# A state-space mixer with routed experts: decay folded into the selection matrices, exponentials over two banks, tiles finished in pairs

## The chip, the core and the metric

One core of one Trainium2 chip runs the whole kernel. The metric is device time in microseconds (us) from one launch, fp32 data, 8192 tokens of 128 features. TensorE (PE) multiplies matrices, VectorE (DVE) and ScalarE (ACT) do elementwise work, GpSimd (POOL) does elementwise work and issues indirect DMAs, SyncE (SP) issues the other DMAs. Each engine runs its own instruction stream in order, and the streams wait for one another on semaphores.

## The reference, cut to what matters

```python
x = L0_attn_x                                     # 8 x 1024 x 128
mod = (silu(c) @ wmod).reshape(8, 6, 1, -1)       # sa, ca, ga, sb, cb, gb; ga, gb clamped away from 0
h = layernorm(x) * (1 + ca) + sa
lifted = tanh(relu(h @ Wl1 + bl1) @ Wl2 + bl2)
xt = relu(concat([h, lifted]) @ Wf1 + bf1) @ Wf2 + bf2
Bm = xt @ W2 + b2; Cm = xt @ W3 + b3              # 16 states each
delta = softplus(xt @ W1 + b1)
dA = exp(-celu(delta[..., :, None] * A))          # celu(z) = z if z > 0 else expm1(z)
h_new = dA * state_init + xt[..., None] * (delta[..., :, None] * Bm[..., None, :])
x = x + ga * einsum('bln,bldn->bld', Cm, h_new)   # the kernel calls this x x1
h = layernorm(x) * (1 + cb) + sb
# routed experts: idx = argmax(h @ Wr + br), gate = softmax at idx
# y = gelu(h @ W1[idx] + b1[idx]) @ W2[idx] + b2[idx]
x = x + gb * gate * y
```

The decay `dA` is the large part: 128 features by 16 states for every token.

## The kernel before, in words

The work has two parts. The first walks over 16 chunks of 512 tokens (features in the partitions, tokens in the columns). The second walks over 72 tiles of 128 tokens that the first has sorted by expert into the DRAM table `rows`.

**The chunk part.** For a chunk, a chain of small products (`turn`, `z1` to `z5`, `zc`, `zb`) makes `xt`, `delta`, `crep` (the C values, repeated) and `cb`. The decay is then worked in four steps k = 0 to 3. In a step, `reps` (L719) spreads `delta` to 128 partitions (16 states by 8 features) with a selection matrix, in four products of 32 rows each that run side by side in four row groups of the array and land in the four PSUM banks `ps_d`. For each bank ScalarE's `exp_1` (L573) computes exp(min(A,0)·delta) into `u`, and VectorE's `arg` (L987) adds max(A,0)·delta. ScalarE's `exp_2` (L582) computes exp(1 − ...) for two banks at once. GpSimd's `weighed` (L1218) multiplies two banks by `crep`, and TensorE's `summed` (L731) adds over the states into `ps_o`. The banks of step k are free for `reps` of step k + 1 when all four `arg` of step k are done (L723). After the four steps come `first_term` and `turn_o`, `residual` (L1001, adds x in PSUM), `x1` (L588, ScalarE copies the sum to the output row), `stats_2`, `moments_2` and `newton` (layer norm), `normed2` (L1037), `turn_h2`, `h2`, `back_h2`, `logits`, the routing steps (`largest` to `choice`, `ranks`, `gate_rows`, `place_1` to `place_3`), and `send` (L1224), which scatters the rows to DRAM with four indirect DMAs on GpSimd's queue.

**Order.** Each step has a number, its slot, in the tables at L91 to L117. A chunk takes 16 slots, and `pipeline` (L128) sorts the steps of all chunks in flight by slot. The slots say nothing of time on the chip, only in which order each engine meets its steps. Chunks 3 to 12 run in a hardware loop with two chunks a turn, the others are written out. PSUM is full: `ps_0`, `ps_1`, four `ps_d`, `ps_o`, `ps_x`.

**The tile part.** A tile has 4 slots. SyncE loads 128 rows of `rows` into `xs`. VectorE's `fetch` (L1177) copies the expert's first-layer weights (`w1s`, 644 columns with the biases) and its second-layer weights (`w2s`, 512 columns) into one of four places, at slot −9, so about three tiles ahead. TensorE does `turn`, `first` (L803) and `second` (L813), ScalarE the copy and four GELUs, VectorE three additions and products of 128 columns (`finish_1` to `finish_3`, L1190), and GpSimd stores the tile with an indirect DMA. Tiles 6 to 65 run in a hardware loop of 12 tiles a turn. At the start of a turn every engine that picks a place by a register loads 12 of them (`picker`, L426): VectorE for the expert, SyncE for the row.

```python
def reps(k):
    ...
        e.wait_ge(arg_ready, NG * c.n + NQ * k)
    ...
    for qd in range(NQ):
        rows_of = slice(32 * qd, 32 * qd + 32)
        e.matmul(ps_d[qd][:, :], sel[rows_of, k, :], delta[rows_of, c.q, :],
                 start=True, stop=True).then_inc(rep_ready, 1)
```

## Time and profile before

| | us |
|---|---|
| median of 3 runs | 730.86 (729.38 to 731.84) |
| the profiled execution's own time | 732.61 |
| its span, first to last instruction | 730.8 |
| PE busy | 546.3 (75%) |
| DVE busy | 523.8 (72%) |
| ACT busy | 500.7 (69%) |
| POOL busy | 447.8 (61%) |
| start up to the first decay step, about | 62 |
| chunks, up to about | 565 |
| tiles, from about 565 | 166 |

The profiled execution ran 1.8 us outside the first and last instruction. No engine is busy throughout, so the busy shares alone don't say what bounds the kernel. The mean granted TensorE clock is 0.83 of full speed (2.4 GHz), which is a mix of stretches at full and at half speed.

### The profile page before, as it was taken

The numbers are of one execution on the slowest core, as the hardware profiler recorded it, in microseconds if no ns is written. First come the engines' busy times: TensorE is split into PE (matmuls) and PEld (weight loads), VectorE is DVE, ScalarE is ACT, GpSimd is POOL, SyncE is SP. The second block draws the span as 40 slices with busy tenths as digits, with TensorE's granted clock in tenths as the row PEclk, the third lists the DMA queues.
The fourth block names the chain that finished last, engine by engine and source line by source line (L and its number), as shares of the span: only waits on it lengthen the run. The fifth ranks groups of instructions, "written<-read, shape, count | busy, mean of one in ns | idle before, by whom it ended". The sixth has DMA issues, their size and how long they took to land.

```text
span 730.8 us, 12506 instructions
## 1 busy us (share of the span) xinstructions
PE 546.3 (75%) x3252; PEld 309.9 (42%) x3252; DVE 523.8 (72%) x1555; ACT 500.7 (69%) x997; POOL 447.8 (61%) x268
## 2 busy tenths in 40 slices
PE   1766567596796886976978879766463699999993
PEld 1422122233233333433333333322223698999993
DVE  2454697978787878688778787777846466786683
ACT  1235777888888889789789798884620566666662
POOL 0001666577968778679688687686844155665563
PEclk9766797797887978978879779786665799999997
DMA  8910000000100101101001011010012454534440
GB/s 264 360 39 1 0 0 1 0 35 10 44 13 32 43 0 43 43 0 43 22 22 43 0 43 43 1 44 12 33 44 76 127 140 125 143 107 139 116 122 3
DMA packets 25310, 43.48 MB, mean 59 GB/s; under 512 B 5677, under 2 KB 17712, under 8 KB 25153
## 3 DMA queue, kind: packets, MB, share of 16 engines
q1 hardware_dynamic: 18880, 26.32, 12.3%
q0 software_dynamic: 6400, 16.82, 6.4%
q8 instruction: 12, 0.20, 0.1%
q14 instruction: 18, 0.14, 0.1%
HBM read 24.74 MB, written 18.91 MB: 60 GB/s over the span
## 4 chain that ended last, share of the span: by engine, by line
PE 54%; DVE 17%; ACT 13%; issue 10%; DMA 2%; POOL 2%; SPq 1%; DVEq 1%; ACTq 0%; POOLq 0%
PE ps_d L728 9%; PE ps L809 8%; DVE u L991 8%; PE ps_o L736 5%; ACT u L579 5%; PE ps L693 4%; PE ps_d L819 3%; PE ps L694 3%; PE ps_o L712 3%; PE ps L679 2%; ACT u L586 2%; PE ps L698 2%; PE ps_o L819 2%; PE ps_x L819 2%; PE ps L702 2%
## 5 line engine op out<-in xcount | busy, mean ns | idle before, releaser
L1220 POOL TENSOR_TENSOR u<-u,crep 128x1024 f32<-128x1024 f32 x128 | 299.4, 2361 | 174.6 <-ACT u L586 174.3
L991 DVE SCALAR_TENSOR_TENSOR u<-ps_d,a_pos,u 128x512 f32<-128x512 f32 x256 | 181.3, 742 | 29.7 <-ACT u L579 29.2
L579 ACT ACTIVATE u<-ps_d,a_neg 128x512 f32<-128x512 f32 x256 | 161.9, 691 | 14.5 <-PE ps_d L728 11.2
L728 PE MATMUL ps_d<-delta,consts 32*128 32x512 f32 x512 | 99.0, 852 | 71.1 <-DVE u L991 71.1
L586 ACT ACTIVATE u<-u 128x1024 f32<-128x1024 f32 x128 | 133.7, 1058 | 20.0 <-DVE u L991 20.0
L1240 POOL DMA_INDIRECT out_dram<-u x72 | 84.6, 1175 | 72.5 <-DVE u L1204 45.9
L639 ACT ACTIVATE u<-ps,x_in 128x128 f32<-128x128 f32 x288 | 82.2, 368 | 50.2 <-PE ps L809 47.6
L809 PE MATMUL ps<-u,x_in 128*128 128x128 f32 x576 | 77.6, 278 | 7.8 <-issue 6.5
L1231 POOL DMA_INDIRECT rows<-row,slot x64 | 63.6, 994 | 27.8 <-issue 16.5
L809 PEld LDWEIGHTS ps<-u,x_in 128*128 128x128 f32 x576 | 71.3, 195 | 8.9 <-issue 7.3
L728 PEld LDWEIGHTS ps_d<-delta,consts 32*128 32x128 f32 x512 | 25.8, 237 | 105.0 <-DVE u L991 96.0
L736 PE MATMUL ps_o<-u,hsel 128*32 128x512 f32 x512 | 60.4, 613 | 1.1 <-POOL u L1220 1.1
L1182 DVE COPY x_in<-ffn 128x644 f32 x72 | 35.7, 496 | 12.9 <-DVE u L1194 2.9
L819 PE MATMUL ps_d<-x_in,u 128*128 128x128 f32 x288 | 38.1, 275 | 0.3 <-ACT u L639 0.3
L1204 DVE TENSOR_TENSOR u<-u 128x128 f32<-128x128 f32 x72 | 21.1, 293 | 23.1 <-issue 20.8
L693 PE MATMUL ps<-h1t,wf 128*128 128x512 f32 x32 | 31.6, 1090 | 6.7 <-DVE base L878 3.7
L819 PEld LDWEIGHTS ps_d<-x_in,u 128*128 128x128 f32 x288 | 35.0, 192 | 0.5 <-ACT u L639 0.5
L736 PEld LDWEIGHTS ps_o<-u,hsel 128*32 128x32 f32 x512 | 15.5, 112 | 45.1 <-issue 27.9
L776 PE MATMUL ps<-base,row 128*128 128x32 f32 x32 | 10.2, 410 | 31.3 <-DVE oh L1083 31.3
L975 DVE SCALAR_TENSOR_TENSOR cb<-ps_o,smalls,crep 128x512 f32<-128x512 f32 x16 | 12.0, 749 | 28.7 <-PE ps_o L712 28.7
L632 ACT ACTIVATE u<-ps_d 128x128 f32<-128x128 f32 x72 | 21.1, 293 | 14.9 <-PE ps_d L801 14.9
L1186 DVE COPY x_in<-ffn 128x512 f32 x72 | 30.3, 421 | 0.0
(168 smaller groups left out, 948.3 us busy)
## 6 DMA issues: line engine op xcount, KB each, us to landing
u<-rows SPq DMA_DIRECT2D x72, 192.5 KB, 2.5
ffn<-ffn_W_dram SPq DMA_DIRECT2D x2, 2048.0 KB, 20.3
x_in<-x_dram SPq DMA_DIRECT2D x1, 3584.0 KB, 15.1
rows<-pad SPq DMA_DIRECT2D x8, 192.5 KB, 4.8
out_dram<-u POOLq DMA_INDIRECT x72, 2.8
rows<-row,slot POOLq DMA_INDIRECT x64, 2.8
consts<-consts_dram SPq DMA_DIRECT2D x1, 760.0 KB, 4.9
x_in<-x_dram SPq DMA_DIRECT2D x2, 256.0 KB, 4.3
```

What stands on the lines that cost most here:

```text
L579: e.activation(u[:, k, qd, :], ps_d[i % NQ][:, :], ACT.Exp, scale=a_neg[:, NK * qd + k:NK * qd + k + 1]).then_inc(e_ready, 1)
L586: e.activation(two, two, ACT.Exp, scale=-1.0, bias=1.0).then_inc(g_ready, 1)
L639: ins = e.activation(hid[:, t.q % 2, f, :], (ps_0, ps_1)[t.q % 2][:, f * P:(f + 1) * P], ACT.Gelu, bias=w1s[:, t.q % 4, F + f:F + f + 1])
L693: e.matmul(ps_1[:, :], wf1[:, 0, :], h1t[:, :], start=True, stop=False)
L728: e.matmul(ps_d[qd][:, :], sel[rows_of, k, :], delta[rows_of, c.q, :], start=True, stop=True).then_inc(rep_ready, 1)
L736: ins = e.matmul(ps_o[32 * qd:32 * qd + 32, :], hsel[:, NK * qd + k, :], u[:, k, qd, :], start=(k == 0), stop=(k == NK - 1))
L809: ins = e.matmul((ps_0, ps_1)[t.q % 2][:, f * P:(f + 1) * P], w1s[:, t.q % 4, f * P:(f + 1) * P], xst[:, t.q % 2, :], start=True, stop=True)
L819: ins = e.matmul(y_banks[t.q % 4][:, 0:D], hid[:, t.q % 2, f, :], w2s[:, t.q % 4, f, :], start=(f == 0), stop=(f == FC - 1))
L991: e.scalar_tensor_tensor(out=u[:, k, qd, :], in0=ps_d[i % NQ][:, :], scalar=a_pos[:, g:g + 1], in1=u[:, k, qd, :], op0=ALU.mult, op1=ALU.a ...
L1220: e.tensor_tensor(u[:, k, q0:q1, :], u[:, k, q0:q1, :], crep[:, c.q, :].unsqueeze(1).broadcast_to([P, q1 - q0, CH]), ALU.mult)\
L1231: e.indirect_dma_start(rows, bass.IndirectOffsetOnAxis(ap=slot[:, c.q, j:j + 1], axis=0), row[:, c.q, j, :], None, bounds_check=last_row, ...
L1240: e.indirect_dma_start(out, bass.IndirectOffsetOnAxis(ap=xs[:, t.q, ROW - 1:ROW].bitcast(U32), axis=0), ys[:, t.q, :], None, bounds_check= ...
```

## The change

- **Decay folded in.** The selection matrix `sel` is now a tile of its own in SBUF: it is loaded with A (a new input `decay`, 128 x 512 fp32) and multiplied once by the 0/1 selection. The product gives A·delta directly. Ahead of each set of four products stand four new bf16 products (ones by 1/32) into the same banks, which add 1.
- **Two banks at once.** The four banks are one tensor. `exp_1` takes two banks, 1024 columns, with bias −1. `arg` takes two banks, max(min(u, 1), 1 + A·delta). Each is issued 8 times a chunk and no longer 16 times.
- **x1.** `residual` writes the sum from PSUM straight to the output row. ScalarE's `x1` is gone. `stats_2` and `normed2` read the row in SBUF, no longer PSUM. The wait for the row's former DMAs (`sent`) moves to `residual`.
- **Tiles.** The two weight copies of `fetch` become one of 1156 columns into one of six places, at slot −13. The three finishing operations run once for two tiles, over 256 columns. Two tiles share a y bank, and three banks are used. The loop starts at tile 8.
- **Slots.** All tables are new. Notably `send` goes from between the chunks' `weighed` to between the fifth and the sixth of them, `summed` 2 and 3 go behind `zc` and `z1`, `tanh_in` goes ahead of the `arg` of k = 1, and `turn_h2` goes ahead of `zb`.

```diff
...
-W1C = F + FC + D
+B1 = 2 * F
+B2 = B1 + FC
+WC = B2 + D
+WRING = 6
...
 TENSOR_SLOTS = dict(
-    reps=(1.31, 3.18, 8.04, 10.76), summed=(17.44, 17.72, 17.73, 17.74), turn=-34.04, z1=-29.77, z2=-24.33, z3=-21.18,
-    z4=-19.28, z5=-15.09, zb=11.27, zc=-13.45, s=13.45, turn_h2=27.49, back_h2=29.16, logits=39.69, ranks=41.23,
-    turn_o=20.88)
+    reps=(-1.05, 6.06, 7.71, 9.58), summed=(17.06, 17.86, 21.24, 21.25), turn=-33.94, z1=-30.08, z2=-25.22, z3=-22.28,
+    z4=-21.27, z5=-18.3, zb=10.32, zc=-14.12, s=13.25, turn_h2=25.78, back_h2=27.87, logits=39.35, ranks=40.63,
+    turn_o=22.26)
 SCALAR_SLOTS = dict(
-    exp_1=(1.18, 4, 4.01, 4.02, 4.88, 4.89, 6.07, 6.97, 9.6, 9.61, 10.38, 10.39, 11.89, 12.27, 12.58, 14.04),
-    exp_2=(4.29, 5.95, 7.05, 7.06, 11.18, 11.79, 14.45, 15.65), h1=-30.21, a1=-27.77, tanh_1=-23.88, tanh_2=-21.39,
-    tanh_3=-20.81, a3=-19.38, x_trans=-17.38, softplus_1=-15.8, softplus_2=-15.59, c_rep=-11.61, x1=22.55,
-    ln_var2=26.82, rstd2=26.94, h2=29.89, probs=39.1)
+    exp_1=(1.34, 2.54, 5.82, 5.83, 9.91, 9.98, 12.47, 12.58), exp_2=(5.19, 5.2, 6.97, 8.67, 10.54, 11.8, 14.28,
+    16.57), h1=-31.02, a1=-27.62, tanh_1=-25.07, tanh_2=-23.96, tanh_3=-21.88, a3=-18.13, x_trans=-16.49,
+    softplus_1=-15.21, softplus_2=-15.14, c_rep=-12.91, ln_var2=27.33, rstd2=27.37, h2=30.27, probs=41.79)
 VECTOR_SLOTS = dict(
-    arg=(3.6, 4.91, 5.01, 5.02, 5.41, 5.42, 7.24, 7.25, 8.81, 9.84, 10.29, 10.3, 11.88, 11.89, 15.28, 15.29),
-    norm2=(24.35, 24.36, 26.59, 26.84, 26.85), normed=-34.49, cols_copy=-29.87, tanh_in=-25.52, softplus_in=-15.07,
-    softplus_out=-12.44, dx=-11.59, cb=11.9, second_term=15.49, first_term=21.16, residual=21.23, normed2=27.8,
-    rows_h2=30.23, largest=39.4, compare=39.89, score=40.19, best=40.47, choice=41.07, denominator=40.56, gate=42.08,
-    gate_rows=42.48, tokens=33.15, place_1=43.42, place_2=42.65, place_3=44.01)
+    arg=(4.37, 4.38, 6.31, 6.32, 10.55, 10.56, 12.58, 14.61), norm2=(22.67, 24.91, 27.28, 27.29, 27.3), normed=-34.88,
+    cols_copy=-30.15, tanh_in=-26.04, softplus_in=-16.54, softplus_out=-13.27, dx=-13.19, cb=13.53, second_term=15.58,
+    first_term=20.94, residual=21.88, normed2=27.82, rows_h2=29.7, largest=38.57, compare=38.61, score=38.96,
+    best=39.92, choice=42.4, denominator=39.32, gate=42.04, gate_rows=43.03, tokens=35.42, place_1=43.29,
+    place_2=43.06, place_3=43.39)
...
 POOL_SLOTS = dict(
-    weighed=(10.04, 12.94, 13.69, 13.7, 13.71, 22.48, 22.49, 24.3), send=57.89)
+    weighed=(12.73, 12.74, 12.75, 12.76, 12.95, 15.56, 21.07, 22.98), send=45.64)
...
-        sel = consts[:, C_SEL:C_SEL + NK * P].rearrange("p (k m) -> p k m", k=NK)
+        sel = sb("sel", [P, NK * P])
+        ones_ch = sb("ones_ch", [P, CH], BF16)
+        thirty2nd = sb("thirty2nd", [P, P], BF16)
+        minus_1 = sb("minus_1", [P, 1])
...
         ps_1 = ps("ps_1")
-        ps_d = [ps("ps_d0"), ps("ps_d1"), ps("ps_d2"), ps("ps_d3")]
+        ps_all = ctx.enter_context(nc.psum_tensor("ps_all", [P, NQ * CH], F32))
+        ps_d = [ps_all[:, i * CH:(i + 1) * CH] for i in range(NQ)]
...
-        TILES = dict(total=NT, slots=TILE_SLOTS, ring=RING, loop_from=6, rounds=(NT - 9) // RING,
+        TILES = dict(total=NT, slots=TILE_SLOTS, ring=RING, loop_from=8, rounds=(NT - 9) // RING,
...
-        y_banks = (ps_o, ps_x, ps_d[3], ps_d[2])
+        N_W = 14
+        y_banks = (ps_o, ps_x, ps_d[3])
+
+        def y_bank(t):
+
+            return y_banks[t.q // 2 % 3]
...
+        def two_banks(half):
+
+            return ps_all[:, 2 * half * CH:2 * (half + 1) * CH].rearrange("p (q c) -> p q c", q=2)
...
             load(consts[:, :], a["consts"])
+            load(sel[:, :], a["decay"])
...
-                def exp_1(i):
-
-                    k, qd = i // NQ, i % NQ
-                    e.wait_ge(rep_ready, NG * c.n + i + 1)
-                    if qd == 0 and c.has(1):
+                def exp_1(k, half):
+
+                    e.wait_ge(rep_ready, NG * c.n + NQ * k + 2 * half + 2)
+                    if half == 0 and c.has(1):
                         e.wait_ge(n_summed, NK * (c.n - 1) + k + 1)
-                    e.activation(u[:, k, qd, :], ps_d[i % NQ][:, :], ACT.Exp,
-                                 scale=a_neg[:, NK * qd + k:NK * qd + k + 1]).then_inc(e_ready, 1)
+                    e.activation(u[:, k, 2 * half:2 * half + 2, :], two_banks(half), ACT.Exp, bias=minus_1[:, :])\
+                        .then_inc(e_ready, 1)
 
                 def exp_2(k, half):
 
-                    e.wait_ge(arg_ready, NG * c.n + NQ * k + 2 * half + 2)
+                    e.wait_ge(arg_ready, HALVES * c.n + 2 * k + half + 1)
                     two = u[:, k, 2 * half:2 * half + 2, :]
                     e.activation(two, two, ACT.Exp, scale=-1.0, bias=1.0).then_inc(g_ready, 1)
-
-                def x1():
-                    e.wait_ge(x1_here, c.n + 1)
-                    if c.has(2):
-                        e.wait_ge(sent[c.q], 16 * J * c.round)
-                    e.activation(row[:, c.q, :, D:2 * D], ps_x[:, :].rearrange("p (j d) -> p j d", d=D), ACT.Copy)\
-                        .then_inc(x1_ready, 1)
...
-                        e.wait_ge(arg_ready, NG * c.n + NQ * k)
+                        e.wait_ge(arg_ready, HALVES * c.n + 2 * k)
                     else:
                         e.wait_ge(gb_here, 2)
                     for qd in range(NQ):
                         rows_of = slice(32 * qd, 32 * qd + 32)
-                        e.matmul(ps_d[qd][:, :], sel[rows_of, k, :], delta[rows_of, c.q, :],
-                                 start=True, stop=True).then_inc(rep_ready, 1)
+                        e.matmul(ps_d[qd], thirty2nd[rows_of, :], ones_ch[rows_of, :], start=True, stop=False)
+                    for qd in range(NQ):
+                        rows_of = slice(32 * qd, 32 * qd + 32)
+                        e.matmul(ps_d[qd], sel[rows_of, k * P:(k + 1) * P], delta[rows_of, c.q, :],
+                                 start=False, stop=True).then_inc(rep_ready, 1)
...
                 def second():
                     e.wait_ge(hid_ready, t.n + 1)
-                    e.wait_ge(w2s_ready, t.n + 1)
-                    if t.has(4):
-                        e.wait_ge(v_y, 2 * t.n - 7)
+                    if t.has(6):
+                        e.wait_ge(v_y, t.n - 5 - t.q % 2)
+                    at = t.q % 2 * D
                     for f in range(FC):
-                        ins = e.matmul(y_banks[t.q % 4][:, 0:D], hid[:, t.q % 2, f, :], w2s[:, t.q % 4, f, :],
+                        ins = e.matmul(y_bank(t)[:, at:at + D], hid[:, t.q % 2, f, :],
+                                       ws[:, t.q % WRING, F + f * D:F + (f + 1) * D],
                                        start=(f == 0), stop=(f == FC - 1))
                     ins.then_inc(y_psum, 1)
...
-                e.tensor_scalar(a_neg[:, :], a_r, 0.0, None, ALU.min)
-                e.tensor_scalar(a_pos[:, :], a_r, 0.0, None, ALU.max)
+                e.tensor_tensor(sel[:, :], sel[:, :], consts[:, C_SEL:C_SEL + NK * P], ALU.mult)
+                e.memset(ones_ch[:, :], 1.0)
+                e.memset(thirty2nd[:, :], 1.0 / 32)
+                e.memset(minus_1[:, :], -1.0)
...
-                def arg(i):
-                    k, qd = i // NQ, i % NQ
-                    g = NK * qd + k
-                    e.wait_ge(e_ready, NG * c.n + i + 1)
-                    e.scalar_tensor_tensor(out=u[:, k, qd, :], in0=ps_d[i % NQ][:, :], scalar=a_pos[:, g:g + 1],
-                                           in1=u[:, k, qd, :], op0=ALU.mult, op1=ALU.add).then_inc(arg_ready, 1)
+                def arg(k, half):
+                    e.wait_ge(e_ready, HALVES * c.n + 2 * k + half + 1)
+                    two = u[:, k, 2 * half:2 * half + 2, :]
+                    e.scalar_tensor_tensor(out=two, in0=two, scalar=1.0, in1=two_banks(half), op0=ALU.min, op1=ALU.max)\
+                        .then_inc(arg_ready, 1)
...
                 def residual():
                     e.wait_ge(o_turned, c.n + 1)
+                    if c.has(2):
+                        e.wait_ge(sent[c.q], 16 * J * c.round)
                     x = (x_in[:, c.n, :] if c.static() else
                          x_in[:, bass.ds(c.n, 1), :].rearrange("p o t -> p (o t)"))
-                    e.tensor_tensor(ps_x[:, :], ps_x[:, :], x, ALU.add).then_inc(x1_here, 1)
+                    e.tensor_tensor(row[:, c.q, :, D:2 * D], ps_x[:, :].rearrange("p (j d) -> p j d", d=D),
...
                 def stats_2():
                     e.wait_ge(x1_ready, c.n + 1)
                     for j in range(J):
-                        ins = e.bn_stats(stats2[:, j, :], ps_x[:, j * D:(j + 1) * D])
+                        ins = e.bn_stats(stats2[:, j, :], row[:, c.q, j, D:2 * D])
...
                     e.wait_ge(rstd2_done, c.n + 1)
                     e.wait_ge(h2_turned, c.n)
                     for j in range(J):
-                        ins = e.tensor_scalar(xn2[:, j, :], ps_x[:, j * D:(j + 1) * D], mv2[:, j, 0:1],
+                        ins = e.tensor_scalar(xn2[:, j, :], row[:, c.q, j, D:2 * D], mv2[:, j, 0:1],
...
-            before, expert_of = picker(e, tile_expert, 3, 3, E - 1)
+            before, expert_of = picker(e, tile_expert, 0, 4, E - 1)
 
             def tile_steps(t):
                 def fetch():
 
                     x = expert_of(t)
-                    if t.has(4):
-                        e.wait_ge(v_y, 2 * t.n - 7)
-                    e.tensor_copy(w1s[:, t.q % 4, :], ffn1[:, bass.ds(x, 1), :].rearrange("p o f -> p (o f)"))\
-                        .then_inc(w1s_ready, 1)
-                    if t.has(4):
-                        e.wait_ge(y_psum, t.n - 3)
-                    e.tensor_copy(w2s[:, t.q % 4, :, :], ffn2[:, bass.ds(x, 1), :, :].rearrange("p o f d -> p (o f) d"))\
-                        .then_inc(w2s_ready, 1)
-
+                    if t.has(WRING):
+                        e.wait_ge(y_psum, t.n - 5)
+                        e.wait_ge(v_y, t.n - 5 - t.q % 2)
+                    e.tensor_copy(ws[:, t.q % WRING, :], ffn[:, bass.ds(x, 1), :].rearrange("p o f -> p (o f)"))\
+                        .then_inc(ws_ready, 1)
+
+                if t.q % 2 == 0:
+                    return [(-13, fetch)]
+                pair = slice(t.q - 1, t.q + 1)
 
                 def finish_1():
                     e.wait_ge(y_psum, t.n + 1)
                     if t.has(RING):
+                        e.wait_ge(stored[t.q - 1], 16 * t.round)
                         e.wait_ge(stored[t.q], 16 * t.round)
-                    e.tensor_tensor(ys[:, t.q, :], y_banks[t.q % 4][:, 0:D], w1s[:, t.q % 4, F + FC:W1C], ALU.add)\
+                    e.tensor_tensor(ys[:, pair, :], y_bank(t)[:, 0:2 * D].rearrange("p (a d) -> p a d", a=2),
+                                    ws[:, (t.q - 1) % WRING:(t.q - 1) % WRING + 2, B2:WC], ALU.add).then_inc(v_y, 1)
+
+                def finish_2():
+                    e.wait_ge(v_y, t.n)
+                    e.tensor_tensor(ys[:, pair, :], ys[:, pair, :], xs[:, pair, 2 * D:3 * D], ALU.mult)\
                         .then_inc(v_y, 1)
 
-                def finish_2():
-                    e.wait_ge(v_y, 2 * t.n + 1)
-                    e.tensor_tensor(ys[:, t.q, :], ys[:, t.q, :], xs[:, t.q, 2 * D:3 * D], ALU.mult)\
-                        .then_inc(v_y, 1)
-
                 def finish_3():
-                    e.wait_ge(v_y, 2 * t.n + 2)
-                    e.tensor_tensor(ys[:, t.q, :], ys[:, t.q, :], xs[:, t.q, D:2 * D], ALU.add).then_inc(y_ready, 1)
-
-                return [(-9, fetch), (6.8, finish_1), (7.4, finish_2), (8, finish_3)]
+                    e.wait_ge(v_y, t.n + 1)
+                    e.tensor_tensor(ys[:, pair, :], ys[:, pair, :], xs[:, pair, D:2 * D], ALU.add)\
+                        .then_inc(y_ready, 2)
+
+                return [(-13, fetch), (6.8, finish_1), (7, finish_2), (7.2, finish_3)]
...
```

## Rows read from the trace of the kernel before

**Rows 1.** Busy us in PE, PEld, DVE, ACT, POOL, then PEclk, DMA share, GB/s.

```profile
160.00:450.00 290.00, 236.09 (x1255) 98.89 (x1252) 229.11 (x622) 249.99 (x392) 226.53 (x121) 0.82 0.07 27
```

**Rows 2.** Chain that ended last, two chunks: start us, us, what.

```profile
271.21 1.07 PE ps_d L728 x8
...
301.64 3.57 PE ps_o L736 x32
...
313.10 2.17 PE ps_d L728 x8
...
318.94 2.09 PE ps_d L728 x8
...
329.22 1.05 PE ps_d L728 x5
```

**Rows 3.** Groups by line and form; columns as in the page's part 5.

```profile
L991 DVE SCALAR_TENSOR_TENSOR u<-ps_d,a_pos,u 128x512 f32<-128x512 f32 x256 | 181.3, 742 | 29.7 <-ACT u L579 29.2
L579 ACT ACTIVATE u<-ps_d,a_neg 128x512 f32<-128x512 f32 x256 | 161.9, 691 | 14.5 <-PE ps_d L728 11.2 <-PE ps_o L736 2.2
L586 ACT ACTIVATE u<-u 128x1024 f32<-128x1024 f32 x128 | 133.7, 1058 | 20.0 <-DVE u L991 20.0
...
L1231 POOL DMA_INDIRECT rows<-row,slot x64 | 63.6, 994 | 27.8 <-issue 16.5 <-DVE slot L1128 11.0
...
L935 DVE TENSOR_SCALAR xn<-x_in,moments 128x128 f32<-128x128 f32 x24 | 6.7, 340 | 0.1
...
L1041 DVE TENSOR_SCALAR xn<-ps_x,mv,rstd_t 128x128 f32<-128x128 f32 x64 | 21.9, 404 | 0.0
...
L782 PE MATMUL ps<-oh,tri 128*128 128x8 bf16 x64 | 7.0, 174 | 0.0
...
L854 DVE TENSOR_TENSOR mod_r<-row 128x1024 f32<-128x1024 f32 x1 | 1.2, 1215 | 0.0
```

**Rows 4.** Timeline, four VectorE additions in a row: start us, us, what.

```profile
80.47 2.73 DVE L991 SCALAR_TENSOR_TENSOR u<-ps_d,a_pos,u 128x512 f32<-128x512 f32 x4 [2.10 <-ACT u L579]
```

**Rows 5.** Stages of 3 us across one chunk's clock change; columns as Rows 1.

```profile
315.00:318.00 3.00, 1.18 (x20) 0.91 (x16) 2.00 (x5) 2.71 (x5) 2.95 (x2) 0.50 0.00 0
...
321.00:324.00 3.00, 3.00 (x9) 1.37 (x6) 1.94 (x4) 2.04 (x5) 3.00 (x2) 0.71 0.00 0
```

**Rows 6.** Timeline where VectorE and GpSimd both work in SBUF.

```profile
318.81 0.86 DVE L1100 TENSOR_SCALAR row<-mod_r,gate 128x128 f32 x4
...
319.67 4.66 POOL L1220 TENSOR_TENSOR u<-u,crep 128x1024 f32<-128x1024 f32 x2 [1.72 <-ACT u L586]
...
492.48 5.07 DVE L1100 TENSOR_SCALAR row<-mod_r,gate 128x128 f32<-128x128 f32 x4
...
492.82 4.65 POOL L1220 TENSOR_TENSOR u<-u,crep 128x1024 f32<-128x1024 f32 x2 [0.85 <-ACT u L586]
```

**Rows 7.** Timeline around the end of one turn of the tile loop.

```profile
639.91 0.29 DVE L1204 TENSOR_TENSOR u<-u 128x128 f32<-128x128 f32 x1 [4.24 <-issue]
...
640.54 0.50 DVE L1182 COPY x_in<-ffn 128x644 f32 x1
...
641.14 1.13 PE L809 MATMUL ps<-u,x_in 128*128 128x128 f32 x8 [1.63 <-issue]
```

**Rows 8.** Chain: two neighbouring tiles, and the first one's place a turn later.

```profile
642.27 0.89 PE ps_o L819 x8
...
644.17 0.89 PE ps_x L819 x8
...
666.79 0.89 PE ps_o L819 x8
```

**Rows 9.** Timeline, last chunk.

```profile
544.23 0.70 DVE L1005 TENSOR_TENSOR ps_x<-ps_x,x_in 128x512 f32<-128x512 f32 x1 [0.75 <-PE ps_x L745]
...
546.76 0.60 ACT L592 ACTIVATE row<-ps_x 128x512 f32<-128x512 f32 x1 [9.56 <-DMA rows<-row,slot]
```

**Rows 10.** Chain at the start.

```profile
6.91 5.75 DMA br<-br_dram
```

83 lines of the change are left out of this document (39 added, 44 removed).

## The prediction

> **What bounds the kernel now.** I read the busy time by stage first. In the repeating part of the chunk loop the engines are busy for 81%, 79%, 86% and 78% of the time (PE, DVE, ACT, POOL: 236.1, 229.1, 250.0 and 226.5 of 290 us) [rows 1]. None is full, so a shorter instruction is worth nothing by itself. What counts is the ring of waits, and I read it in the chain of waits over two chunks. The same step comes back after 329.22 − 271.21 = 58.0 us, so a chunk takes 29.0 us [rows 2]. From the last `reps` (318.94) the chain stays on TensorE for 16 us: z3, zb, turns, z4, s, z5, `reps` of the next chunk, four `summed` (3.57 us) and z1. Then it passes to ScalarE and VectorE for the decay steps until `reps` of k = 2 (313.10) and k = 3 (318.94).
>
> That second leg has holes in TensorE's work, and the clock shows them: from 315 to 318 TensorE is busy 1.18 us and granted 0.50, which is the 1.2 GHz level, and it comes back to the 2.4 GHz level only during 321 to 324, when TensorE is busy all the time [rows 5]. The same group of products takes 1.07 us at the high level and 2.09 to 2.17 at the low one [rows 2].
>
> In the tile part I read the chain at one tile. Neighbouring tiles are 1.90 us apart, all of it TensorE, but a turn of 12 tiles takes 666.79 − 642.27 = 24.52 us instead of 22.7 [rows 8]. The timeline at the turn's end tells why: VectorE stands still for 4.24 us while it loads its registers, then finishes a tile, then copies the next weights at 640.54, and TensorE starts at 641.14 after 1.63 us of idleness [rows 7]. So VectorE's stall, and not TensorE, is late there.
>
> **The change part by part, against the profiled execution's 732.6 us.** It lies 1.75 us over the median of the runs, and I take that off at the end.
>
> *Pairs on ScalarE and VectorE.* An `exp_1` keeps ScalarE for 161.9 / 256 = 0.63 us in the mean and takes 0.69 alone [rows 3]. Four `arg` in a row take 2.73, 0.68 each [rows 4]. `exp_2` over 1024 columns takes 1.06 alone, and one VectorE operation over 1024 columns 1.2 [rows 3]. The new `exp_1` reads PSUM, so I take 1.1, and 1.2 for `arg`. Saved per pair are 2 x 0.63 − 1.1 = 0.16 and 2 x 0.68 − 1.2 = 0.16, which is 1.3 us of ScalarE and as much of VectorE in a chunk. `x1` takes off another 0.60 [rows 9]. On the path it is different: a step needed 0.69 + 4 x 0.68 = 3.4 us from `reps` to the last `arg`, and now 1.1 + 2 x 1.2 = 3.5. The pairs free the engines and shorten no step.
>
> *The products that add 1.* They stand behind the wait for `arg`, so they are on the path. The trace has no bf16 product of 512 columns. An fp32 product leaves two records (8 for a group of four) and a bf16 one a single record (64 for 64 products of `ranks`) [rows 2, 3]. That bounds a group between nothing, if it hides in the first weights' loading, and half of 1.07 at the high clock, half of 2.1 at the low one. It isn't below nothing by itself; what it could do through the clock is a rival below. I take the middle, 0.25 and 0.5, since nothing in the rows is nearer to either end. Two of the four groups lie in the slow stretch.
>
> *One chunk by the new order.* I wrote down each engine's order from the slots and placed the steps one after another with the durations above, from the end of `h2` as time 0. Before, `reps` of k = 0 starts at 3.3, k = 2 at 15.8, k = 3 at 21.6, and z4 ends at 28.7. With the change: z5 and `turn` change places, k = 0 starts at about 3.2. `summed` 2 and 3 now come after z1, which helps a1 by 0.5, but a1 is not what is late. k = 1 starts at 9.75 as before. `first_term`, `residual` and `tanh_in` stand ahead of both `arg` of k = 1, which end at 15.7. k = 2 starts at 15.75, no change. From k = 2 to k = 3: 2.1 + 0.5 + 3.5 = 6.1 at the low clock against 5.84 before, +0.3. From k = 3 to z4 only the added 0.5 comes on the path: z3, zb, `turn_h2` and z4 are the same set. Back to the start the new order saves 0.1 to 0.4, since `h2` is done before z4. Sum: +0.3 + 0.5 − 0.1 to 0.4 = +0.4 to +0.7 by the middle price, −0.2 if the new products cost nothing. I take +0.3, for 12 of the 16 chunks: +3.6 us.
>
> *Moved: `send`.* Its four DMAs keep GpSimd for about 4 x (0.99 + 0.26) = 5 us, with 16.5 us of issuing gaps over 64 of them [rows 3]. They stood ahead of the first `weighed` of a chunk; now k2's second half and both of k3 are behind them. By my placing, the last `weighed` ends at about 7.2 and `summed` 3 asks for it at 8.9, so nothing new is late, with 1.7 us of cover; without it each us is a us of the chunk. In the last chunk it helps: ScalarE's `x1` waits, in the end for the DMAs of an earlier `send`. That `send` now stands ahead of k3, where GpSimd would wait for `exp_2` anyway. The sum was there at 544.23 + 0.70 = 544.9 and `x1` began at 546.76 [rows 9], so some 2 us go: −2.
>
> *`residual` to SBUF.* The wait for `sent` comes on VectorE, with `tanh_in` and the next `arg` behind it. In the loop these DMAs are a chunk earlier than before and long landed. Cost 0.
>
> *`normed2` from SBUF.* Four took 0.34 each from PSUM (21.9 / 64) and `normed` from SBUF 0.28 (6.7 / 24) [rows 3]: −0.25 in a chunk, off the path.
>
> *Start.* One more load of 256 KB ahead of the last small one, whose landing of 5.75 us is on the path [rows 10]; I put 1 us, from nothing to 2. To multiply `sel` takes half of the 1.2 us of the 1024 columns [rows 3]. Together +1.5. VectorE is on the chain in the first chunks and its pairs give about that back: 0 together.
>
> *Tiles.* `fetch` is a tile further ahead, 1.9 us, and the pair's operations need fewer VectorE instructions. The stall of 4.24 us stays, but the weights of one more tile are there. The 1.8 us that a turn loses should go, five times: −9. Next would be TensorE itself, at 1.90 a tile. The tail costs +1: two stores behind the last pair.
>
> Sum: 732.6 + 3.6 − 2 − 9 + 1 = 726.2. Less 1.75, 724.5; I say 725.
>
> **A rule that speaks against the change.** VectorE and GpSimd get in each other's way in SBUF: four `gate_rows`, SBUF to SBUF, took 0.86 us where GpSimd waited for them, and 5.07 where its multiplication had begun at 492.82 [rows 6]. `arg` and today's `normed2` read PSUM and show nothing of the kind. The change makes `normed2` such an operation. The Trainium skill says it too (SBUF — State Buffer, SBUF: two separate sides): a VectorE instruction that uses both SBUF ports and a GpSimd one hold the shared ports exclusively, whichever starts first. By that rule `normed2` could wait for a whole `weighed`; the trace agrees in kind.
>
> **The rivals.**
> 1. *The clock* (faster). If the added products and the shifted holes keep TensorE at 2.4 GHz longer, `reps` 2 and 3, z3 and zb lose their surplus: 1.1 + 1.0 + 1 to 2 us. For it: already every second chunk shows one of these groups at the high level. Against: the new order leaves about as little work between `logits` and k = 3. Some 2 us in 12 chunks: 725 − 24 = 701.
> 2. *VectorE's block* (slower). `gate_rows` and `normed2` sit between `arg` of k = 2 and of k = 3, and GpSimd starts k2 there. A `weighed` takes 4.65 / 2 = 2.3 us [rows 6], so waiting costs up to 2 x 2.3 us a chunk. Ahead of `turn_h2` there are about 2.5 us of cover at the low clock; beyond that it is paid. With 1 to 1.5 us in 14 chunks, or the same from the new products and `send`: 725 + 17 = 742. It decides as soon as VectorE enters `gate_rows` after the start of a `weighed`, as at 492.48.
> 3. *The tile gap stays* (the change doesn't do what it says). If the stall is paid elsewhere, because `finish_1` waits first, the −9 are lost: 734.
>
> **How the numbers follow.** The forecast (the loop within about 0.4 us a chunk, the tile gap gone) has 0.40, with an own range of 716 to 731. The clock has 0.25, the block 0.23, the tile gap 0.12. A measurement of this kernel tells 0.3%, 2.2 us, from no change. Faster: 0.34 + 0.25 = 0.59. Within: 0.06 + 0.04 + 0.01 = 0.11. Slower: 0.08 + 0.22 = 0.30. The range from 704 to 744 leaves out the outer parts of the clock's case and of the block's, some 2 in 10.
>
> **What would show it.** Right: turns of 22.7 to 22.9 us in the tile part and no idle TensorE at its `first`; 8 `exp_1` at 1.1 and 8 `arg` at 1.2 a chunk; 29.0 to 29.7 us between chunks, with the low clock still around k = 3; no ScalarE wait for DMAs in the last chunk. Wrong: `normed2` or `gate_rows` of over 1 us (rival 2), a granted clock well over 0.82 in the loop (rival 1), or `reps` that take over 0.3 us more at the high clock.

## The result, and the profile after

| | before | after |
|---|---|---|
| median | 730.12 us (729.03 to 731.84, 4 runs) | 736.88 us (735.45 to 738.45, 4 runs) |
| ratio | 1 | 1.0098, interval 1.0074 to 1.0122 |
| span of the profiled execution | 730.8 us | 734.2 us |
| mean granted clock | 0.826 | 0.807 |

The change makes the kernel 1% slower. The forecast was 725 us and faster; the median is inside the range of 704 to 744, on the other side of no change. The same stage as [rows 1], of the kernel after (busy us of PE, PEld, DVE, ACT, POOL, then the granted clock, DMA share, GB/s):

```profile
160.00:450.00 290.00, 231.79 (x1322) 102.01 (x1320) 221.20 (x515) 221.25 (x285) 216.06 (x113) 0.77 0.07 25
```

Every engine is less busy than in [rows 1], ScalarE by 29 us, and yet fewer chunks pass. The groups that answer to [rows 3], of after (busy us, mean ns, idle time before them and what ended it):

```profile
L997 DVE SCALAR_TENSOR_TENSOR u<-u,ps_all 128x1024 f32<-128x1024 f32 x128 | 151.4, 1214 | 25.4 <-ACT u L587 25.2
L587 ACT ACTIVATE u<-ps_all,minus 128x1024 f32<-128x1024 f32 x128 | 135.4, 1110 | 41.5 <-PE ps_all L732 38.1 <-PE ps_o L740 3.3
...
L1109 DVE TENSOR_SCALAR row<-mod_r,gate 128x128 f32 x40 | 29.6, 804 | 0.0
L1050 DVE TENSOR_SCALAR xn<-row,mv,rstd_t 128x128 f32<-128x128 f32 x64 | 21.1, 392 | 0.0
```

The pairs cost what I took (1.1 and 1.2 us). What is new is `gate_rows`: 804 ns in the mean for the 40 of the loop's turns. The same group of the kernel before:

```profile
L1100 DVE TENSOR_SCALAR row<-mod_r,gate 128x128 f32 x40 | 8.6, 280 | 0.0
```

Where the time went can be read at `first_term`, once a chunk. Timelines of before, then of after, chunks 0, 2 and 13:

```profile
101.04 0.74 DVE L998 SCALAR_TENSOR_TENSOR o<-ps_o,mod_t,y 128x512 f32<-128x512 f32 x1
...
161.90 0.74 DVE L998 SCALAR_TENSOR_TENSOR o<-ps_o,mod_t,y 128x512 f32<-128x512 f32 x1
...
480.86 0.74 DVE L998 SCALAR_TENSOR_TENSOR o<-ps_o,mod_t,y 128x512 f32<-128x512 f32 x1
```

```profile
91.89 0.75 DVE L1004 SCALAR_TENSOR_TENSOR o<-ps_o,mod_t,y 128x512 f32<-128x512 f32 x1 [0.56 <-PE ps_o L740]
...
158.37 0.75 DVE L1004 SCALAR_TENSOR_TENSOR o<-ps_o,mod_t,y 128x512 f32<-128x512 f32 x1 [2.17 <-PE ps_o L740]
...
495.92 0.75 DVE L1004 SCALAR_TENSOR_TENSOR o<-ps_o,mod_t,y 128x512 f32<-128x512 f32 x1 [0.21 <-PE ps_o L740]
```

The period of a chunk is, here and below, the time from chunk 2 to chunk 13 over 11: (480.86 − 161.90) / 11 = 29.0 us before, (495.92 − 158.37) / 11 = 30.7 after. The ledger of the two traces: start up to chunk 2 −3.5, chunks 2 to 13 +18.6, the last two chunks −5.2, from there to the first tile −0.6, tiles −7.6, behind the last product +1.7. That is +3.4, the difference of the spans. The medians differ by 6.8, because the profiled execution of before (732.61 us) lay 2.5 us above this median, and that of after (736.33 us) 0.6 below its own.

The place inside a chunk is in the timeline of after. `gate_rows` (x4 in one line: its four instructions) starts in a gap between two `weighed`, and the next `weighed` starts 0.25 us later:

```profile
323.80 2.96 DVE L1109 TENSOR_SCALAR row<-mod_r,gate 128x128 f32 x4
...
324.05 2.44 POOL L1231 TENSOR_TENSOR u<-u,crep 128x1024 f32<-128x1024 f32 x1 [1.48 <-ACT u L594]
...
327.04 0.16 DVE L1124 TENSOR_TENSOR base<-base,ps 128x8 f32<-128x8 f32 x1
...
327.34 2.05 PE L694 MATMUL ps<-h1t,wf 128*128 128x512 f32 x2 [1.08 <-DVE base L1124]
```

The chain of waits of after runs through just these (start us, us, what):

```profile
323.88 0.56 DVE row L1109 x3
324.45 2.04 issue
326.49 0.27 DVE row L1109
...
327.04 0.17 DVE base L1124
```

The records of the four in that chunk (ns least, median and most, first and last start):

```profile
L1109 DVE TENSOR_SCALAR row<-mod_r,gate x4: 274/284/2377, 323.8 to 326.5; 128x128 f32 x4
```

One of the four takes 2377 ns, the others 274 to 286. The chain draws it as 2.04 us of "issue". It is the third: it starts at 324.19, behind the start of `weighed` at 324.05, and ends at 326.57, just behind the end of `weighed` (324.05 + 2.44 = 326.49). The fourth starts at 326.49 and takes its usual 0.27. Undisturbed, the four start 0.20 us apart, so the last one starts 0.59 us behind the first; a `weighed` that comes later than that meets none of them. Behind `gate_rows` on VectorE stands `place_1` (L1124), which reads the bank `ps_1` that `z3` (L694) is about to overwrite; so `z3` waits for it, with TensorE idle for 1.08 us. The stages of 3 us around it (columns as above):

```profile
315.00:318.00 3.00, 0.93 (x13) 0.84 (x16) 2.97 (x4) 2.50 (x4) 1.93 (x2) 1.00 0.00 0
318.00:321.00 3.00, 3.00 (x26) 1.37 (x27) 1.84 (x16) 2.03 (x4) 3.00 (x2) 0.50 0.00 0
321.00:324.00 3.00, 0.27 (x12) 0.18 (x13) 2.47 (x4) 3.00 (x5) 1.57 (x1) 0.50 0.00 0
324.00:327.00 3.00, 2.26 (x12) 0.60 (x12) 2.97 (x7) 1.90 (x4) 2.44 (x1) 0.50 0.00 0
327.00:330.00 3.00, 2.66 (x3) 1.17 (x4) 3.00 (x11) 1.52 (x2) 1.46 (x2) 0.50 0.04 14
330.00:333.00 3.00, 3.00 (x10) 1.63 (x9) 0.99 (x4) 1.79 (x3) 2.39 (x3) 0.73 0.47 175
```

The two stages with the least work on TensorE, 0.93 and 0.27 us, lie ahead of the collision: there it waits for `arg`, as before. What the collision adds is the idle 1.08 us up to 327.34. But the 1.2 GHz level (0.50) now lasts from 318 to beyond 330, where before it was back between 321 and 324 [rows 5]. `z3` is two products, each with two records. The first ran at the low level in both kernels (2.05 us in after, 2.00 before); the second tells the levels apart. Timelines of after, then of before:

```profile
329.18 1.91 PE L695 MATMUL ps<-th,wf_neg 128*128 128x512 f32 x2
```

```profile
322.80 1.02 PE L694 MATMUL ps<-th,wf_neg 128*128 128x512 f32 x2
```

### The profile page after: what moved, and what is told of

Same layout as the page of the kernel before. It is cut to its first block, busy times and chain, and to the rows that moved or that the text cites. A ratio compares the mean times of both kernels' runs of the same rounds, so it can differ in the third digit from the quotient of the medians.

```text
span 734.2 us, 12260 instructions
## 1 busy us (share of the span) xinstructions
PE 562.3 (77%) x3508; PEld 325.4 (44%) x3508; DVE 508.8 (69%) x1249; ACT 477.7 (65%) x853; POOL 448.2 (61%) x268
## 4 chain that ended last, share of the span: by engine, by line
PE 63%; DVE 16%; issue 9%; ACT 5%; POOL 4%; DMA 1%; SPq 1%; DVEq 0%; ACTq 0%; POOLq 0%
PE ps L813 9%; PE ps_o L740 8%; PE ps_all L732 8%; DVE u L997 7%; PE ps L694 4%; PE ps L695 3%; ACT u L587 3%; PE ps_o L823 3%; PE ps_x L823 3%; PE ps_all L823 3%; DVE row L1109 3%; PE ps_all L729 3%; PE ps L707 2%; PE ps L699 2%; PE ps L680 2%
## 5 line engine op out<-in xcount | busy, mean ns | idle before, releaser
L997 DVE SCALAR_TENSOR_TENSOR u<-u,ps_all 128x1024 f32<-128x1024 f32 x128 | 151.4, 1214 | 25.4 <-ACT u L587 25.2
L587 ACT ACTIVATE u<-ps_all,minus 128x1024 f32<-128x1024 f32 x128 | 135.4, 1110 | 41.5 <-PE ps_all L732 38.1
L729 PE MATMUL ps_all<-ones_ch,thirty2nd 32*128 32x512 bf16 x256 | 31.2, 477 | 85.1 <-DVE u L997 85.1
L732 PE MATMUL ps_all<-delta,sel 32*128 32x512 f32 x512 | 94.5, 823 | 0.0
L1192 DVE COPY x_in<-ffn 128x1156 f32 x72 | 55.2, 768 | 10.0 <-DVE u L1204 6.3
L694 PE MATMUL ps<-h1t,wf 128*128 128x512 f32 x32 | 31.6, 1089 | 18.8 <-DVE base L1124 13.1
L1109 DVE TENSOR_SCALAR row<-mod_r,gate 128x128 f32 (+1 forms) x64 | 43.2, 739 | 0.0
L559 ACT ACTIVATE a<-ps,bf_all 128x512 f32<-128x512 f32 x16 | 11.0, 687 | 41.1 <-PE ps L695 34.9
L732 PEld LDWEIGHTS ps_all<-delta,sel 32*128 32x128 f32 x512 | 32.7, 241 | 2.8
L633 ACT ACTIVATE u<-ps_all 128x128 f32<-128x128 f32 x72 | 21.0, 292 | 16.0 <-PE ps_all L805 15.7
L805 PE MATMUL ps_all<-consts,u 128*128 128x128 f32 x72 | 20.3, 281 | 12.7 <-DMA u<-rows 12.7
```

Of the source, the lines that this page charges most:

```text
L587: e.activation(u[:, k, 2 * half:2 * half + 2, :], two_banks(half), ACT.Exp, bias=minus_1[:, :])\
L732: e.matmul(ps_d[qd], sel[rows_of, k * P:(k + 1) * P], delta[rows_of, c.q, :], start=False, stop=True).then_inc(rep_ready, 1)
L997: e.scalar_tensor_tensor(out=two, in0=two, scalar=1.0, in1=two_banks(half), op0=ALU.min, op1=ALU.max)\
L1109: ins = e.tensor_scalar(row[:, c.q, j, 2 * D:3 * D], mod_r[:, bass.ds(c.round, 1), :].rearrange("p o d -> p (o d)"), gate[:, j:j + 1], Non ...
```

## The experiments

My theory after this comparison was rival 2, at another place than I had put it: VectorE's `gate_rows` and GpSimd's `weighed` collide, and `z3` pays through `place_1`. The rivals were the added products, `send`'s new place, and the slots themselves. Each kernel was timed in three rounds beside the kernel before; the times are medians, with their range.

### The place of gate_rows

**gate_behind_normed2.** One number of after:

```diff
-    best=39.92, choice=42.4, denominator=39.32, gate=42.04, gate_rows=43.03, tokens=35.42, place_1=43.29,
+    best=39.92, choice=42.4, denominator=39.32, gate=42.04, gate_rows=43.95, tokens=35.42, place_1=43.29,
```

> The changed kernel with one slot moved: gate_rows on VectorE goes behind place_1, place_2, place_3 and normed2. Theory 1 (the block): in the changed kernel gate_rows stands still for 2 us under a weighed of GpSimd, and place_1, for which z3 on TensorE waits, is behind it. Then z3 starts where reps of k = 3 ends, a chunk goes from 30.7 us to 29.2 to 29.8, and the time from 736.9 to about 717 to 724. Theory 2 (the added bf16 products lengthen the path and the low clock): a chunk stays at 30.7 and the time at 735 to 738.

Measured: 717.72 us (712.63 to 719.12), ratio 0.980 (0.9758 to 0.9843). The period is 29.2 us, `gate_rows` takes 275 ns. The expectation of theory 1 came in, the collision is gone and the kernel beats both. But `send` now waits on GpSimd for `gate_rows`, and `weighed` stands behind `send`. The waits of this kernel over the whole span (us, times, longest):

```profile
POOL rows L1242 <- DVE row L1109: 49.4, 15, 12.6
PEld ps_o L740 <- POOL u L1231: 40.6, 21, 4.5
```

**gate_between.** The same number at 43.5, behind the three `place` steps and ahead of `normed2`.

```diff
-    best=39.92, choice=42.4, denominator=39.32, gate=42.04, gate_rows=43.03, tokens=35.42, place_1=43.29,
+    best=39.92, choice=42.4, denominator=39.32, gate=42.04, gate_rows=43.5, tokens=35.42, place_1=43.29,
```

> The kernel after with one number changed: `gate_rows` in slot 43.5, behind `place_2`, `place_1` and `place_3` and ahead of `normed2`, not behind `normed2` (43.95, as in gate_behind_normed2, 717.72 us). Theory: what the slots of the change cost is VectorE's block by one `weighed` of GpSimd (4.7 us), and its price is set by what waits behind the blocked instruction. In the kernel after that is `place_1`, for which `z3` waits; behind the places nothing waits for `gate_rows` but `send` and `normed2`. With `gate_rows` at 43.5, `z3` is free of it as in gate_behind_normed2, and `send` gets its row 1 to 2 us earlier than there (where GpSimd waited 2.6 us for it, 10 times). If the block stays away from the four short instructions: 28.3 to 29.2 us a chunk, 705 to 718 us. Rival: the four instructions now meet the next `weighed`, one of them waits 2 to 4 us, and `normed2` behind it, for which TensorE's `turn_h2` waits: 29.5 to 31 us a chunk, 722 to 738 us.

Measured: 711.38 us (710.61 to 713.33), ratio 0.9729 (0.9687 to 0.9771), period 28.4 us. The waits are smaller, as expected:

```profile
POOL rows L1242 <- DVE row L1109: 37.2, 15, 11.2
PEld ps_o L740 <- POOL u L1231: 24.0, 19, 3.3
```

The theory's time came in, but its condition did not: `gate_rows` is still blocked, 555 ns in the mean for the 40 of the loop. Its first instruction now starts under a `weighed` that is already running, and takes 1.4 us. A block stays, shorter than before, and it has nobody behind it for whom `z3` waits. The chunk is 2.3 us shorter than in after; how much of that is the free `place_1` and how much the shorter block wasn't separated.

**gate_on_scalar.** The collision itself taken away: the four multiplications on ScalarE, at 43.03 of its list.

```diff
@@ block.scalar
+                def gate_rows():
+                    e.wait_ge(gate_ready, c.n + 1)
+                    if c.has(2):
+                        e.wait_ge(sent[c.q], 16 * J * c.round)
+                    for j in range(J):
+                        ins = e.activation(row[:, c.q, j, 2 * D:3 * D],
+                                           mod_r[:, bass.ds(c.round, 1), :].rearrange("p o d -> p (o d)"),
+                                           ACT.Copy, scale=gate[:, j:j + 1])
+                    ins.then_inc(gate_rows_ready, 1)
@@ block.vector
                 def gate_():
                     e.wait_ge(denominator_ready, c.n + 1)
+                    e.wait_ge(gate_rows_ready, c.n)
-                def gate_rows():
...
```

> The kernel after with `gate_rows` computed by ScalarE (four multiplications of 128x128 by a column, in slot 43.03 of its list) and no longer by VectorE; everything else and all slots as after. It takes away the collision itself, not its place. Theory (VectorE's and GpSimd's instructions block one another, and that costs the middle of each chunk 1.5 to 2 us): `place_1` no longer stands behind a blocked instruction, `z3` starts as soon as its sum is there, the chunk falls from 30.7 to 28.8 to 29.4 us, 710 to 722 us, less four instructions of 0.2 to 0.3 us on ScalarE, which is busy 221 of 290 us. Rival (the slots themselves, not the block, cost the time: ScalarE or TensorE's order): the period stays at 30.3 to 30.8 us, 733 to 740 us.

Measured: 696.40 us (695.46 to 697.77), ratio 0.9522 (0.9482 to 0.9562). That is 5% under the kernel before, and more than I expected: the period is (457.30 − 156.70) / 11 = 27.3 us. Its stage, its `gate_rows`, and the waits for GpSimd that are left:

```profile
160.00:450.00 290.00, 236.75 (x1472) 106.54 (x1470) 217.14 (x535) 256.03 (x362) 241.06 (x129) 0.86 0.08 30
```

```profile
L622 ACT ACTIVATE row<-mod_r,gate 128x128 f32 x40 | 12.7, 394 | 0.0
```

```profile
PEld ps_o L749 <- POOL u L1231: 17.4, 21, 3.5
ACT crep L572 <- POOL u L1231: 9.0, 11, 1.0
```

The four now take 4 x 0.394 = 1.6 us instead of 4 x 0.804 = 3.2, ScalarE, busy for 221 of the 290 us in after, had the room, and the granted clock in the stage is 0.86 against 0.77.

**before_gate_scalar** and **old_slots_gate_scalar.** Is that edit good by itself, or is it the price of the change's slots? The same edit in the kernel before, and in the kernel with pairs and new tiles but the old slots (below):

```diff
-    ln_var2=26.82, rstd2=26.94, h2=29.89, probs=39.1)
+    ln_var2=26.82, rstd2=26.94, h2=29.89, probs=39.1, gate_rows=42.6)
```

> The kernel before with the same single edit that took the kernel after from 736.9 to 696.4 us: `gate_rows` on ScalarE (slot 42.6 of its list) and no longer on VectorE. Theory (the 40 us of that edit are the price of the block that the change's slots brought): in the kernel before, where the four instructions start ahead of `weighed` and take 281 ns each, there is little to win: VectorE gets 1.1 us a chunk back, ScalarE, with 250 of 290 us busy and 16 exponentials a chunk, gets 1.3 us more. 28.4 to 29.4 us a chunk, 720 to 735 us. Rival (VectorE's list is too full in both kernels, and the edit is worth as much in either): 26.5 to 27.8 us a chunk, 695 to 712 us.

> The kernel with the folded decay, the pairs and the two-tile turns in the old slots of the chunks (pairs_tiles_once, 720.84 us) and `gate_rows` on ScalarE (slot 42.6). It differs from gate_on_scalar (696.4 us) by the chunk's slots and by x1, which stays on ScalarE. Theory A (the change's slots are the better ones once the block is gone): the old slots gain little from the edit, 712 to 722 us, and gate_on_scalar stays 15 us or more ahead. Theory B (the slots are worth nothing in themselves; ScalarE with pairs has the room, and taking the four instructions from VectorE is the gain): 692 to 705 us here too.

Measured:

| kernel | `gate_rows` on VectorE | on ScalarE |
|---|---|---|
| before | 730 to 732 | 732.83 (728.86 to 734.68), ratio 1.0019 (0.9995 to 1.0043) |
| folded decay, pairs and tiles, old slots | 720.84 | 724.84 (722.69 to 725.61), ratio 0.9908 (0.9872 to 0.9943) |
| after | 736.88 | 696.40 |

In the old slots the edit gains nothing or loses 4 us (the second of the two lies 3 us above the upper end of what I expected): the period rises from 29.0 to 29.8 us and from 28.1 to 29.2, and the last two chunks give about as much back. In the new slots the edit gains 40. So what it removes is something that cost little in the old slots. What the new slots are worth without it depends on where `gate_rows` is: with it on ScalarE in both, 724.84 − 696.40 = 28 us, but the old slots are hurt by that edit; with it on VectorE and free in the loop of both (rstd_ahead below), 720.84 − 702.01 = 19 us. The change had the best order of all these kernels, and one collision hid it. The kernels also differ in `x1` (ScalarE, or VectorE's `residual`) and in `send`, so these us are of the slots and `x1` together; `x1` alone was not tried.

**block_in_before.** The opposite test: bring the collision into the kernel before, by a later slot.

```diff
-    gate_rows=42.48, tokens=33.15, place_1=43.42, place_2=42.65, place_3=44.01)
+    gate_rows=42.9, tokens=33.15, place_1=43.42, place_2=42.65, place_3=44.01)
```

> The kernel before with one slot moved: gate_rows goes behind newton, where the weighed of k = 2 has begun or is about to, and ahead of place_1, for which z3 waits. Theory 1 (the block) makes the loss of the changed kernel here too, with nothing folded and nothing paired: gate_rows from 0.86 to 3 us or more for four, z3 late by 1.5 to 2, a chunk from 29.0 to 30.7 or so, the time 745 to 760. If an SBUF operation of VectorE only loses time for another reason that the change brought, 729 to 733.

Measured: 787.44 us (783.52 to 789.84), ratio 1.0739 (1.0702 to 1.0775), period 34.0 us. The theory had the sign, and not the size: 27 us above its range. The timeline shows the same chain, with two `weighed` in a row instead of one:

```profile
311.86 5.06 DVE L1100 TENSOR_SCALAR row<-mod_r,gate 128x128 f32 x4
312.10 4.73 POOL L1220 TENSOR_TENSOR u<-u,crep 128x1024 f32<-128x1024 f32 x2 [1.72 <-ACT u L586]
...
316.84 0.15 DVE L1115 TENSOR_TENSOR base<-base,ps 128x8 f32<-128x8 f32 x1
...
317.14 2.04 PE L693 MATMUL ps<-h1t,wf 128*128 128x512 f32 x2 [3.67 <-DVE base L1115]
```

The third `gate_rows` stands through the first `weighed` and the fourth through the second:

```profile
L1100 DVE TENSOR_SCALAR row<-mod_r,gate x4: 280/1328/2374, 311.9 to 314.5; 128x128 f32 x4
```

Moving four short instructions behind a few other short ones makes the old kernel 7.4% slower. The collision alone can do it.

**rstd_ahead.** What was still open is why the change's slots bring the collision, since `gate_rows` follows the last `arg` of its step directly in both kernels. The timelines of ScalarE tell it. Before:

```profile
318.10 0.31 ACT L597 ACTIVATE lnv<-mv,eps 128x4 f32<-128x4 f32 x1
...
318.55 1.04 ACT L586 ACTIVATE u<-u 128x1024 f32<-128x1024 f32 x1
```

After:

```profile
322.91 1.05 ACT L594 ACTIVATE u<-u 128x1024 f32<-128x1024 f32 x1
323.86 0.29 ACT L598 ACTIVATE lnv<-mv,eps 128x4 f32<-128x4 f32 x1
```

Before, ScalarE does the layer norm's `ln_var2` and `rstd2` and then the `exp_2` that releases the next `weighed`; after, it does `exp_2` first. So `weighed` comes 0.25 us behind the first `gate_rows` (324.05 − 323.80) instead of 0.86 (319.67 − 318.81, [rows 6]), and it has to come more than 0.59 us behind. The edit of after is this order alone:

```diff
-    softplus_1=-15.21, softplus_2=-15.14, c_rep=-12.91, ln_var2=27.33, rstd2=27.37, h2=30.27, probs=41.79)
+    softplus_1=-15.21, softplus_2=-15.14, c_rep=-12.91, ln_var2=26.5, rstd2=26.52, h2=30.27, probs=41.79)
```

> The kernel after with ScalarE's `ln_var2` and `rstd2` ahead of the `exp_2` of k = 2, first half (slots 26.5 and 26.52, not 27.33 and 27.37), where the kernel before has them; VectorE's and GpSimd's lists are those of after. Theory: the two short steps (0.29 and 0.18 us, some 0.5 us with what lies between) are what kept `weighed` from starting before the fourth `gate_rows`. `exp_2` then ends 0.5 us later, `weighed` starts some 0.7 us after the first `gate_rows` and the four run at 275 to 290 ns; `z3` no longer waits for `place_1`; 28.0 to 29.2 us a chunk, 702 to 718 us, with no wait of `send` for `gate_rows`. Rival (the pair step itself has become too short, the order on ScalarE doesn't matter): `gate_rows` stays at 700 to 800 ns, 30.5 us a chunk, 732 to 740 us.

Measured: 702.01 us (700.90 to 704.48), ratio 0.9638 (0.9593 to 0.9682), at the lower edge of what I expected. The 40 `gate_rows` of the loop take 282 ns, and the period is 27.4 us, below my 28.0. The timeline of rstd_ahead:

```profile
335.71 0.87 DVE L1109 TENSOR_SCALAR row<-mod_r,gate 128x128 f32 x4
336.37 2.41 POOL L1231 TENSOR_TENSOR u<-u,crep 128x1024 f32<-128x1024 f32 x1 [0.82 <-ACT u L594]
...
337.16 2.47 DVE L1050 TENSOR_SCALAR xn<-row,mv,rstd_t 128x128 f32<-128x128 f32 x4
```

`weighed` comes 0.66 us behind the first of the four, and the fourth started 0.59 behind it: that is enough, by 0.08 us. `normed2` (L1050) now stands in its place, 2.47 us for four where after has 1.12, but `place_1` is through before it, and `z3` follows `reps` without a wait. The low clock is shorter for it. Its stages of 3 us:

```profile
333.00:336.00 3.00, 1.14 (x20) 1.06 (x24) 2.74 (x7) 2.97 (x6) 2.55 (x2) 0.50 0.00 0
336.00:339.00 3.00, 3.00 (x13) 1.00 (x10) 2.97 (x11) 1.93 (x3) 2.46 (x2) 0.50 0.00 0
339.00:342.00 3.00, 3.00 (x11) 1.49 (x10) 2.86 (x8) 2.54 (x4) 2.39 (x3) 0.88 0.23 87
```

The stage ahead of these has 0.98. Counted from such stages, the 1.2 GHz level lasts about 6.8 us of this chunk, 10.2 in the kernel before and 13.6 in after. So of the 3.3 us a chunk that the collision costs, TensorE's wait for `place_1` is 1.1; the longer low clock is the likely source of most of the rest, but no run separates the two. VectorE's and GpSimd's lists are exactly those of after, and no work was taken from anyone. Two different ways to keep `gate_rows` clear of `weighed`, this one and gate_on_scalar, end at the same 27.3 to 27.4 us a chunk. That makes this collision the cause of the lost time, and leaves no loss for anything else in the slots to explain.

### The place of send

**both_moved.** gate_behind_normed2 with `send` back in its old slot, behind every `weighed`, so that it can't hold them up:

```diff
-    weighed=(12.73, 12.74, 12.75, 12.76, 12.95, 15.56, 21.07, 22.98), send=45.64)
+    weighed=(12.73, 12.74, 12.75, 12.76, 12.95, 15.56, 21.07, 22.98), send=57.89)
```

> The changed kernel with gate_rows behind normed2 and send back at its place ahead of a chunk's first weighed. With gate_rows alone moved, send waits up to 2.6 us for gate_rows, and crep and summed 2 and 3 then wait for GpSimd (25 us each in ten chunks), a chunk takes 29.2 us. If that wait is what is left of the loss, a chunk goes to 27.3 to 28.3 and the time to 703 to 714, with some us back at the end. If GpSimd's order is covered anyway, a chunk stays at 29.2 and the time at 716 to 720.

Measured: 738.91 us (737.51 to 740.23), ratio 1.0092 (1.0064 to 1.0120), period 30.7 us. A miss. Two of its waits and a group:

```profile
DVE row L1013 <- DMA rows<-row,slot: 36.7, 14, 5.0
PEld ps_x L756 <- DVE xn L1050: 26.8, 16, 4.5
```

```profile
L1050 DVE TENSOR_SCALAR xn<-row,mv,rstd_t 128x128 f32<-128x128 f32 x64 | 65.4, 1080 | 0.0
```

`residual` writes to the row, so it waits for the DMAs that still read that row. With a late `send` that wait is up to 5.0 us on VectorE, and `normed2` then falls into a `weighed` (1080 ns instead of 392), with TensorE waiting for it. Which of the two costs more wasn't separated. `residual` to SBUF asks for an early `send`: with this `residual`, `send` can't be undone alone.

### The parts of the change

**tiles_alone.** The kernel before with the new tile part only (one weight array, ring of six, `finish` for two tiles, `fetch` a tile earlier):

```diff
...
-        w1s = x_in[:, :, :].rearrange("p c t -> p (c t)")[:, 0:4 * W1C].rearrange("p (q f) -> p q f", q=4)
+        ws = x_in[:, :, :].rearrange("p c t -> p (c t)")[:, 0:WRING * WC].rearrange("p (q f) -> p q f", q=WRING)
...
-                return [(-9, fetch), (6.8, finish_1), (7.4, finish_2), (8, finish_3)]
+                return [(-13, fetch), (6.8, finish_1), (7, finish_2), (7.2, finish_3)]
...
```

> The kernel before with only the new tile part (weights in one copy, six places, a tile further ahead, finishing in pairs). If the gap at the end of a turn was VectorE's register loading with too few weights ahead, the tile part loses 7 to 8 us as in the changed kernel, and the tail gives back 1: 723 to 724. If it owed that gain to what the chunk part leaves behind, 730.

Measured: 724.06 us (722.77 to 725.97), ratio 0.9919 (0.9894 to 0.9944), as expected.

**pairs_old_slots.** The kernel before with the decay folded into `sel`, the products that add 1, and pairs, in the old slots; `x1`, `send` and tiles as before:

```diff
...
-    exp_1=(1.18, 4, 4.01, 4.02, 4.88, 4.89, 6.07, 6.97, 9.6, 9.61, 10.38, 10.39, 11.89, 12.27, 12.58, 14.04),
+    exp_1=(1.18, 4.01, 4.88, 6.07, 9.6, 10.38, 11.89, 12.58),
...
-    arg=(3.6, 4.91, 5.01, 5.02, 5.41, 5.42, 7.24, 7.25, 8.81, 9.84, 10.29, 10.3, 11.88, 11.89, 15.28, 15.29),
+    arg=(4.91, 5.02, 5.42, 7.25, 9.84, 10.3, 11.89, 15.29),
...
```

> The kernel before with the folded decay, the added products and the pairs of exp_1 and arg alone, in the order of the kernel before (each pair at the place of one of its two); x1, send and the tiles as before. If the pairs themselves bring on the block (exp_2 of k = 2 is ready before gate_rows is through), a chunk takes 30 us or more and the time is 745 to 755. If the new slots bring it on, a chunk takes 29.2 to 29.6 and the time is 733 to 739.

Measured: 726.63 us (726.00 to 727.18), ratio 0.9945 (0.9924 to 0.9967); period 28.15 us, 0.85 less than before. Both of my cases were slower than this. Here `gate_rows` starts ahead of `weighed` and runs free:

```profile
291.79 0.87 DVE L1110 TENSOR_SCALAR row<-mod_r,gate 128x128 f32 x4
...
292.39 4.81 POOL L1230 TENSOR_TENSOR u<-u,crep 128x1024 f32<-128x1024 f32 x2 [0.80 <-ACT u L592]
```

So pairs are worth something in the chunk loop, and alone they don't bring the collision. But they take most of the distance: `weighed` comes 0.60 us behind the first `gate_rows` instead of 0.86, and the fourth starts 0.59 behind it. Of the 0.27 us of margin before, 0.01 is left; the new slots only had to take a little more.

**pairs_and_tiles**, and **pairs_tiles_once**, which also has after's slots for the work done once (`TENSOR_ONCE`, `SCALAR_ONCE`, `VECTOR_ONCE`):

> Folded decay and pairs in the old slots (alone 726.6, a chunk at 28.15 us) together with the new tile part (alone 724.1, against 730.2). If the parts are independent, 726.6 - 6.1 = 720.5, that is 719 to 722.

> The same with the changed kernel's tables for the steps that run once (set-up, gate columns, first layer norm). The changed kernel begins its first first_term at 91.9 us, the kernel before at 101.0. If the gain at the start comes from these tables, it is 5 to 9 us here and the time 711 to 716; if it comes from the slots of the chunks, 719 to 722.

Measured: 721.75 us (720.12 to 723.89), ratio 0.9852 (0.9824 to 0.9879), and 720.84 us (719.77 to 723.99), ratio 0.9861 (0.983 to 0.9892). The parts add up: 0.55% and 0.81% apart, 1.36% by their sum, 1.48% together. The slots of the work done once bring nothing that can be measured in the time. In the two traces the first `first_term` comes at 104.48 and at 98.92 us all the same, 5.6 us earlier with them, so a part of what the change gains at the start may be in them.

**no_plus_one.** The products that add 1 left out, so that the decay's argument lacks that 1 and the result is another:

```diff
-                    for qd in range(NQ):
-                        rows_of = slice(32 * qd, 32 * qd + 32)
-                        e.matmul(ps_d[qd], thirty2nd[rows_of, :], ones_ch[rows_of, :], start=True, stop=False)
```

> The changed kernel without the bf16 products that add 1 (so the decay's argument lacks that 1). Theory 1 (the block): the wait of gate_rows and z3 behind it stay, only the products' own time goes, 0.12 us at the high clock and 0.25 at the low one, four a chunk: a chunk at 30 to 30.7, the time 727 to 737. Theory 2 (the products): a chunk at about 29 and the time at 710 to 718.

Measured: 731.97 us (729.88 to 734.83, 10 runs), ratio 1.0018 (0.9998 to 1.0038). `gate_rows` stays at 803 ns and the period at 30.5 us. The products cost 736.9 − 732.0 = 4.9 us in all, 0.3 us a chunk (0.2 by the period); they are not where the loop's +1.7 came from. This is their price beside the collision; without it they were not taken out.

## Why the prediction was wrong, step by step

**The step that failed** is the pricing of rival 2: "Ahead of `turn_h2` there are about 2.5 us of cover at the low clock". I had the mechanism, the row, the instruction and even the point from which it decides, "as soon as VectorE enters `gate_rows` after the start of a `weighed`", but two things were off. First, the cover. I looked only at `normed2` and whom it releases. Between `gate_rows` and `normed2` stands `place_1`, and `z3` waits for it; it had no cover at all. When a block is feared, everything behind it on that engine up to the next idle moment has to be asked for its waiters. Second, the point. `gate_rows` is four instructions, and the first needn't enter after `weighed`: it entered 0.25 us before, and the third was caught. The collision happens in every chunk of the loop. The chunk paid +1.7 us against the "+0.3" of my order, and the collision by itself costs 30.7 − 27.4 = 3.3, more than twice the 1 to 1.5 of the rival. I gave the rival a chance of 0.23, with a trace in which `weighed` came just as `gate_rows` ended: 318.81 + 0.86 = 319.67 [rows 6]. The fourth had started 0.27 us before that. This was the whole margin; the pairs took nearly all of it (pairs_old_slots), and the slots showed what would take the rest: `ln_var2` (26.82) and `rstd2` (26.94) went behind an `exp_2`. I placed the steps of each engine by when they end, and not by when they would free GpSimd too early.

**"The pairs free the engines and shorten no step."** For the step that was right, at either level of the clock. From `reps` of k = 2 to k = 3 I put 6.1 us, and in after it is 323.94 − 317.93 = 6.0. With pairs in the old slots and the first of the two at the high level it is 5.2 (286.72 and 291.93), and so it was before (341.74 and 346.98). And yet the pairs take 0.85 us off a chunk there. The granted clock from 160 to 450 us is 0.85 against 0.82. How much of the 0.85 us is the clock and how much the freed engines wasn't separated.

**"The products that add 1": 0.25 and 0.5 us a group.** The mechanism was right, the size two to three times too large. A group takes 0.40 at the high level and 0.61 at the low one, but the fp32 group behind it gets shorter: 1.92 us in after at the low level against 2.09 [rows 2]. Removing them gave 0.3 us a chunk, where my sum had 0.5 from k = 2 to k = 3 and 0.5 behind it. The low bound I had set, hidden loading, was the nearer one. I had also added it up wrongly: with new products that cost nothing, my terms give −0.3 to −0.6 and not −0.2.

**"One chunk by the new order", +0.3.** Wrong by its sign as well as its size: without the collision the new order makes chunks of 27.4 (rstd_ahead) and 27.3 us (gate_on_scalar), 1.6 to 1.7 less than before. I had placed the steps with the durations of before, some of them at the low level; the granted clock of the stage is 0.86 in both kernels against 0.82 [rows 1], which my placing had no way to show. Rival 1 had priced some 2 us a chunk by the clock, and about that much lay under the collision; that all of it comes through the clock is not shown.

**`send`, covered by 1.7 us.** Right in after, wrong as soon as its inputs come later: with `gate_rows` behind `normed2` TensorE's weight loading waits 40.6 us for `weighed`. **`residual`'s wait, cost 0.** Right because `send` moved with it; both_moved shows up to 5.0 us a wait if it doesn't. **Last chunk, −2.** The right sign: no ScalarE wait for DMAs is left, and the last two chunks are 5.2 us shorter, more than that wait alone. **`normed2` from SBUF, −0.25.** Right: a median of 341 ns against 403. The mean of 392 comes from chunk 0, where two of the four stand behind a `weighed`.

**Start, 0.** Chunk 0 comes 9.2 us earlier, of which 3.5 are left at chunk 2. I had priced two loads and one multiplication and waved at the pairs. The experiment with the once-only slots doesn't settle what they gave; the gain at the start is open.

**Tiles, −9 and +1.** The right mechanism. In after's chain the same place comes back after 12 tiles in 22.75 us (24.52 before, [rows 8]):

```profile
597.31 0.89 PE ps L813 x8
...
620.06 0.89 PE ps L813 x8
```

And VectorE's stall stays, as I had put it, now with TensorE running on:

```profile
649.79 0.42 DVE L1204 TENSOR_TENSOR u<-ps_o,x_in 128x256 f32<-128x256 f32 x1 [4.12 <-issue]
```

In the ledger that is −7.6 us for the part and +1.7 behind it; tiles_alone gave 730.2 − 724.1 = 6.1 in sum, against my 8.

**The sum.** In profiled time I had +3.6 (loop) −2 −9 +1 = −6.4; the traces say +18.6 −3.5 −5.2 −0.6 −7.6 +1.7 = +3.4. Everything but the loop is on the side I said or better. The loop, with 15 of its 18.6 us not foreseen, is the miss.

**The rule I had weighed.** The Trainium skill (SBUF — State Buffer, SBUF: two separate sides) says that of VectorE and GpSimd whoever starts first holds the shared ports for the whole instruction. The traces agree: in after the third `gate_rows`, which started 0.15 us behind `weighed`, stood to its end at 326.49, and in rstd_ahead the fourth, 0.08 us ahead of it, ran in 0.28 us. The same section says that ScalarE never waits on those ports, and gate_on_scalar agrees: 394 ns in the mean, where VectorE's had 804.

## What to carry to other kernels

When a change moves a step of several short SBUF-to-SBUF instructions on VectorE, look at where GpSimd's long operations start (the last instruction of the step has to start ahead of them, not only the first), and list what stands behind the step on VectorE up to its next idle moment, with who waits for each: the price of a block is paid by that queue. What holds such a step safe may be two small steps on a third engine that happen to delay the long operation, so a change of order there counts too. And try a reordered kernel once with the suspected collision taken out: here it hid 35 to 40 us, and the verdict on the other edits turned around.

## What the runs showed of the hardware

- A VectorE step of four instructions is not safe because its first one starts ahead of GpSimd: the third took 2.38 us instead of 0.28 when `weighed` began 0.25 us after the first. With two `weighed` back to back the third stood through one and the fourth through the other, 5.06 us for the four, while GpSimd needed 4.73 for its two, against 4.66 undisturbed [rows 6]. Nearly all of the price falls on VectorE.
- It was enough that the last of the four started ahead of `weighed`, by 0.01 us in pairs_old_slots and by 0.08 in rstd_ahead.
- `arg`, with one operand in PSUM and one in SBUF, was never held: all 128 of after took 1191 to 1223 ns, many of them while `weighed` ran.
- A group of four row-tiled bf16 products of 512 columns takes 0.40 us at the high clock and 0.61 at the low one, and the fp32 group that accumulates onto it is then shorter by 0.17 at the low one.
- ScalarE does the 128x128 multiplication by a column in 394 ns; VectorE, undisturbed, in 275.
